# Other orders for the first two chunks of a cross network, with outer products added from PSUM

**Trace summary.** The page is one execution under the profiler, slowest core; times in us unless marked ns, Lnnn a source line. Parts: engine busy times, 40 slices in busy tenths (PEclk is TensorE's granted clock), DMA queues, the critical chain, the costliest instruction groups (busy, mean ns, idle before and its releaser), DMA issues.

```text
span 2443.2 us, 46467 instructions
## 1 busy us (share of the span) xinstructions
PE 2357.8 (97%) x11709; PEld 2059.9 (84%) x11709; DVE 1915.5 (78%) x5381; ACT 572.5 (23%) x1448; POOL 1443.9 (59%) x1041
## 2 busy tenths in 40 slices
PE   0799999999999999999999999999999999999999
PEld 0688888888888888888887888888888888888886
DVE  5577777777888777888887888788887888888884
ACT  4222222222222222222223111111111111111111
POOL 7488876788768887676667444344443444434440
PEclk9899999999999999999999999999999999999999
DMA  6343333433444334444446321222212212122110
GB/s 174 79 95 80 86 79 80 89 81 86 89 100 91 82 86 89 100 104 106 98 101 162 89 55 44 52 51 45 55 44 52 53 44 55 44 52 53 43 41 1
DMA packets 429819, 183.84 MB, mean 75 GB/s; under 512 B 148473, under 2 KB 427354, under 8 KB 429763
## 3 DMA queue, kind: packets, MB, share of 16 engines
q1 hardware_dynamic: 424771, 182.00, 32.6%
q0 software_dynamic: 4992, 1.29, 0.5%
HBM read 160.06 MB, written 23.10 MB: 75 GB/s over the span
## 4 chain that ended last, share of the span: by engine, by line
PE 93%; POOL 2%; DMA 2%; issue 1%; DVE 1%; SPq 1%; ACT 0%; DVEq 0%; ACTq 0%; POOLq 0%
PE y_ps L1204 18%; PE y_ps L1205 18%; PE y_ps L1207 18%; PE y_ps L1206 18%; PE zo_ps L1188 9%; PE zo_ps L1189 4%; PE z_ps L1178 3%; PE z_ps L1179 2%; POOL area L376 1%; DMA area<-w_dram 1%; POOL po_lo L380 1%; PE zo_ps L1190 1%; SPq L421 0%; PE xa_ps L1161 0%; PE y_ps L1333 0%
## 5 line engine op out<-in xcount | busy, mean ns | idle before, releaser
L1041 DVE SCALAR_TENSOR_TENSOR acc<-y_ps,x,acc 128x200 f32<-128x200 f32 x4736 | 1649.9, 417 | 416.3 <-PE y_ps L1207 400.6
L1204 PE MATMUL y_ps<-w_hi,hT 128*128 128x500 f32 (+1 forms) x2048 | 800.3, 391 | 4.2 <-DMA w_st<-w_stack 2.8
L1205 PE MATMUL y_ps<-w_hi,hT 128*128 128x500 f32 (+1 forms) x2048 | 787.4, 384 | 0.0
L1207 PE MATMUL y_ps<-w_st,hT 126*128 126x500 f32 (+1 forms) x2048 | 786.7, 384 | 0.0
L1206 PE MATMUL y_ps<-w_lo,hT 128*128 128x500 f32 (+1 forms) x2048 | 785.4, 383 | 0.0
L639 POOL TENSOR_TENSOR hT<-h_raw,hT 128x128 fp32r<-128x128 f32 x127 | 59.0, 465 | 747.9 <-ACT hT L835 747.9
L1204 PEld LDWEIGHTS y_ps<-w_hi,hT 128*128 128x128 f32 x2048 | 390.0, 190 | 69.3 <-issue 3.2
L1207 PEld LDWEIGHTS y_ps<-w_st,hT 126*128 126x128 f32 x2048 | 385.9, 188 | 70.3
L1206 PEld LDWEIGHTS y_ps<-w_lo,hT 128*128 128x128 f32 x2048 | 385.5, 188 | 70.0
L1205 PEld LDWEIGHTS y_ps<-w_hi,hT 128*128 128x128 f32 x2048 | 390.0, 190 | 57.9
L380 POOL TENSOR_TENSOR po_lo<-area,po_hi 128x1280 fp32r<-128x1280 f32 x128 | 382.3, 2987 | 43.3 <-ACT po_hi L842 42.7
(11 more groups left out here) (117 smaller groups left out, 1431.3 us busy)
## 6 DMA issues: line engine op xcount, KB each, us to landing
area<-z_turned SPq DMA_DIRECT2D x384, 175.5 KB
area<-x_turned SPq DMA_DIRECT2D x63, 409.5 KB
z_turned<-z_turn SPq DMA_DIRECT2D x512, 28.0 KB, 1.6
h_raw<-z_turned SPq DMA_DIRECT2D x127, 64.0 KB
h_raw<-z_turned SPq DMA_DIRECT2D x381, 21.0 KB
area<-w_dram SPq DMA_DIRECT2D x38, 200.0 KB, 4.1
near_out<-x_turned SPq DMA_DIRECT2D x128, 58.5 KB
area<-z_turned SPq DMA_DIRECT2D x128, 58.5 KB
```

The costliest lines, as they stand in the source:

```text
L1041: nc.vector.scalar_tensor_tensor(out=to, in0=part, scalar=scale, in1=to if f >= 2 else zo_sb[:, u, f * O:(f + 1) * O], op0=ALU.mult, op1=A ...
L1204: nc.tensor.matmul(y, hT[:, u, 0, :], w_hi[:, cols], start=True, stop=False)
L1205: nc.tensor.matmul(y, hT[:, u, 1, :], w_hi[:, cols], start=False, stop=False)
L1207: nc.tensor.matmul(y, hT[0:RS, u, 2, :], w_st[0:RS, cols], start=False, stop=True).then_inc(y_done, 1)
```

**Timings so far.**

| | before |
|---|---|
| median of 3 runs | 2448.37 us (2444.32 to 2448.71) |
| time of the profiled execution | 2444.93 us |
| its span in the profile | 2443.2 us |
| PE matmul busy | 2357.8 us, 97% |
| DVE busy | 1915.5 us, 78% |
| POOL busy | 1443.9 us, 59% |
| ACT busy | 572.5 us, 23% |
| PE's share of the chain that ended last | 93% |

**Reference program.**

```python
x0 = x                                   # (512, 39, 16)
h = x
for W, b in ((W0, b0), (W1, b1), (W2, b2)):   # W: (200, 39, 39 or 200)
    z = einsum('bfd,bgd,ofg->bod', x0, h, W) + b[None, :, None]
    h = relu(z)
    xs.append(h)
z = sum(concatenate(xs, axis=1), axis=2)      # (512, 600)
h = relu(concatenate([z, dense_ctx], axis=1) @ W_top1 + b_top1)
h = relu(h @ W_top2 + b_top2)
y = h @ W_top3
```

**Change tried.**

- The 24 and 12 turns of the identity on PE are gone, and with them PE's wait for `pairs_blank`.
- For the first two chunks `take_zo` on ACT is gone: a new `add_zo` on DVE adds the two halves of the outer products from PSUM into `acc`. For chunk 0 this and the closing sum (`finish_z`) come in step 1.
- On PE `outer(0)` moves from step 0, half 12, to step 1, half 2, and `outer(1)` from half 6 to half 8 of step 1; `layer0(2)` moves from half 14 to 10 of step 0, `layer0(3)` to the start of step 1.
- POOL, ACT and DVE get orders to match; ACT's `take_chunk(5)` now stands ahead of `relu12(0)`.

```diff
--- before.py
+++ after.py
@@ -48,7 +48,6 @@
 NFLY = 4
 LATE = 2
 HEAD = 4
-WARM = 24
 EARLY = list(range(27, 32)) + list(range(43, 58))
 assert len(EARLY) == NG
 
@@ -666,19 +665,19 @@
                 gather(0, f)
             sum0(0)
             rest0(pool, nc.gpsimd, 1)
-            product_out(pool, nc.gpsimd, 0, 0)
             product0(pool, nc.gpsimd, 2)
-            rest_out(pool, nc.gpsimd, 0, 0)
             sum0(1)
             rest0(pool, nc.gpsimd, 2)
             product0(pool, nc.gpsimd, 3)
-            hidden_lo(1, 1)
-            product_out(pool, nc.gpsimd, 1, 1)
+            product_out(pool, nc.gpsimd, 0, 0)
             sum0(2)
             rest0(pool, nc.gpsimd, 3)
-            rest_out(pool, nc.gpsimd, 1, 1)
+            hidden_lo(1, 1)
+            rest_out(pool, nc.gpsimd, 0, 0)
+            product_out(pool, nc.gpsimd, 1, 1)
             product0(pool, nc.gpsimd, 4)
             sum0(3)
+            rest_out(pool, nc.gpsimd, 1, 1)
             rest0(pool, nc.gpsimd, 4)
             steps = 11
             for c in range(1, NCH - 1):
@@ -901,32 +900,30 @@
             take_x0(0, 0, 0)
             product_hi_first(0)
             product_hi_first(1)
-            take_near(2, 0)
             take_z0(0)
             relu0(0)
             hidden_hi_first()
+            take_near(2, 0)
             take_chunk(3)
             product_hi(1, 1)
             take_near(3, 1)
             take_chunk(4)
             take_z0(1)
             relu0(1)
-            pairs_hi(0, 0)
+            product_hi(2, 0)
             take_near(4, 0)
-            product_hi(2, 0)
-            take_x0(1, 1, 1)
-            hidden_hi(1, 1)
-            take_zo(0, 0)
             take_z0(2)
             relu0(2)
             product_hi(3, 1)
-            pairs_hi(1, 1)
-            relu12(0)
+            pairs_hi(0, 0)
+            take_x0(1, 1, 1)
+            hidden_hi(1, 1)
             take_chunk(5)
             take_z0(3)
             relu0(3)
+            pairs_hi(1, 1)
             product_hi(4, 0)
-            take_zo(1, 1)
+            relu12(0)
             for c in range(1, NCH - 2):
                 step1(c)
 
@@ -1041,39 +1038,46 @@
                         nc.vector.scalar_tensor_tensor(
                             out=to, in0=part, scalar=scale, in1=to if f >= 2 else zo_sb[:, u, f * O:(f + 1) * O],
                             op0=ALU.mult, op1=ALU.add).then_inc(summed, 1)
-                    if k == NU - 1 and q:
+                    if k == NU - 1 and q and not (late and n == 0):
                         finish_z(n, u, F * n0 + done[second, F - 1])
                     between(2 * pos + q)
 
             def finish_z(n, u, done):
                 dve.wait_ge(summed, done)
                 wait(dve, z1_relu, n)
-                if isinstance(n, int) and n < LATE:
-                    dve.wait_ge(zo_copied, n + 1)
-                    for part in (0, 1):
-                        nc.vector.tensor_tensor(acc[:, u, part, :], acc[:, u, part, :], zo_sb[:, u, part * O:(part + 1) * O],
-                                                ALU.add).then_inc(zo_added, 1)
-                    dve.wait_ge(zo_added, 2 * n + 2)
                 nc.vector.tensor_tensor(z1_sum[:], acc[:, u, 0, :], acc[:, u, 1, :], ALU.add).then_inc(z_done, 1)
+
+            def add_zo(n, done):
+                dve.wait_ge(zo_mm, n + 1)
+                dve.wait_ge(summed, done)
+                nc.vector.tensor_tensor(acc[:, n, 0, :], zo_ps[:, 0:O], acc[:, n, 0, :], ALU.add).then_inc(zo_added, 1)
+                nc.vector.tensor_tensor(acc[:, n, 1, :], zo_ps[:, O:2 * O], acc[:, n, 1, :], ALU.add).then_inc(zo_copied, 1)
+                dve.wait_ge(zo_added, n + 1)
+                dve.wait_ge(zo_copied, n + 1)
 
             def step1(c, u):
                 def between(q):
                     if isinstance(c, int) and c < LATE:
                         if (c, q) == (0, 3):
                             z0_add(1)
-                        if (c, q) == (0, 5):
+                        if (c, q) == (0, 4):
                             turn0(1, 1)
-                        if (c, q) == (0, 13):
+                        if (c, q) == (0, 9):
                             z0_add(2)
+                        if (c, q) == (0, 11):
+                            turn0(2, 0)
                         if (c, q) == (1, 0):
-                            turn0(2, 0)
+                            z0_add(3)
+                        if (c, q) == (1, 1):
+                            add_zo(0, F)
+                            finish_z(0, 0, F)
                         if (c, q) == (1, 2):
-                            z0_add(3)
-                        if (c, q) == (1, 4):
                             turn0(3, 1)
-                        if (c, q) == (1, 6):
+                        if (c, q) == (1, 5):
                             turn1(0, 0)
-                        if (c, q) == (1, 9):
+                        if (c, q) == (1, 7):
+                            add_zo(1, F + 4 * UNIT)
+                        if (c, q) == (1, 10):
                             z0_add(4)
                         if (c, q) == (1, 12):
                             turn0(4, 0)
@@ -1216,17 +1220,17 @@
                             layer0(1)
                         if (c, q) == (0, 6):
                             turn_x0(4, 0)
-                        if (c, q) == (0, 12):
+                        if (c, q) == (0, 10):
+                            layer0(2)
+                        if (c, q) == (1, 0):
+                            layer0(3)
+                        if (c, q) == (1, 2):
                             outer(0)
-                        if (c, q) == (0, 14):
-                            layer0(2)
-                        if (c, q) == (1, 1):
+                        if (c, q) == (1, 4):
                             turn_x0(5, 1)
-                        if (c, q) == (1, 3):
-                            layer0(3)
-                        if (c, q) == (1, 6):
+                        if (c, q) == (1, 8):
                             outer(1)
-                        if (c, q) == (1, 10):
+                        if (c, q) == (1, 11):
                             layer0(4)
                         if (c, q) == (1, 14):
                             outer(2)
@@ -1268,12 +1272,6 @@
                         outer(n + 1)
                     unit_half(n, u, ALONE, q)
 
-            def keep_warm(count):
-                for _ in range(count):
-                    transpose(spare_ps[:, 0:P], ident[:])
-
-            pe.wait_ge(pairs_blank, 2)
-            keep_warm(WARM)
             turn_x0(0, 0)
             pe.wait_ge(x0_four, 1)
             for t in range(NT):
@@ -1283,7 +1281,6 @@
                     turned.then_inc(far0_turned, 1)
             turn_x0(1, 1)
             turn_x0(2, 0)
-            keep_warm(WARM // 2)
             pe.wait_ge(w0_done, 1)
             layer0(0)
             pe.wait_ge(z0_relu, 1)
```

**Predicted.** PE was taken to bound the kernel (busy 97% of the span, 93% of the chain). Waits 12.3 + clock 4 + opening 1 - new costs 2.5 = 14.8 us gained, so 2433.6 us, range 2428 to 2441.

**Outcome.** The edit saved 0.5% of the run time.

The changed kernel takes 2435.68 us (median of 5 runs, 2432.70 to 2437.44) against 2447.33 us before (median of 5, 2444.32 to 2448.71). The ratio is 0.995, 95% interval 0.9937 to 0.9963: 11.65 us less. The profiled execution took 2437.44 us with a span of 2435.7 us; the profiled one of before had 2443.2 us. That is 7.5 us for this one pair; the medians are the measure. The interval of the ratio stands for a gain of 9.1 to 15.4 us. The five runs of either kernel spread over some 4.5 us, and 29 further runs of the kernel before, taken beside the experiments, over 11.4 us (2439.71 to 2451.16), so differences of a few us between kernels are not told from the medians alone.

The account below looks back on a forecast made before the run.

Parts of the forecast that it names:

- both waits go: 12.3 us of gain: PE's early waits, 8.2 us in step 1 for chunk 5's window and 4.1 us for outer(0), both vanish: 12.3 us.
- 4 us back from the clock: PE runs at the lower clock after each wait; without the waits, an estimated 4 us of work time returns.
- the additions matter through the order alone: DVE's two additions from zo_sb, 5.06 us before the closing sum, overlap POOL's work; only their place in the order counts.
- the opening gains 1 us net: Opening: no turns (about 1.7 us) and earlier take of z0, against layer0(0) at half speed (about 2 us): net 1 us.
- new costs: 2.5 us: POOL's dense order may delay chunk 1's hidden rows, outer(1), outer(2); chunk 5's far rows wait in DMA queue: 2.5 us.
- what PE gains there lasts: PE's gain in the first 160 us should last to the end, as PE has no large gap afterwards.

**Why the prediction was right.**

Right was the time (2433.6 us forecast, 2435.68 measured; a gain of 14.8 us forecast, 11.65 measured against 2447.33 before). But the sum was made of PE's waits, and that is not how the time was won, so the close agreement is in part luck.

- **Main cause.** How far ahead PE could be at the end of the opening was set by when POOL had the outer products of chunk 2, the third chunk, for which PE waits at outer(2) in both kernels (1.61 and 1.56 us). Before, DVE's two additions (5.06 us) and closing sum (2.12 us) of chunk 0 stood ahead of its turn of z0 of chunk 2, at 110.12 us; the store, the loads and POOL's products hang on it. After, the turn stands at 90.00 us, the products start at 112.12 instead of 123.33 us, and outer(2) starts 11.24 us earlier (122.53 against 133.77 us). With the additions read from PSUM and ACT's copies gone, which shortens this chain, but the old order, the kernel before took 2439.18 us (before 2445.50). With only the turn and the window of chunk 5 made earlier it took 2439.22 us. These two gains of 6.3 us would add up to about the whole, but they don't add: in the changed kernel with the addition put back to SBUF 9.85 us of gain stayed (2434.76 against 2444.61 us), which the intervals do not tell from the whole. Both shorten one chain, and in the changed kernel it is the new order that does it.
- **Step "both waits go: 12.3 us of gain".** Both went, but as a way to count it failed. With the window of chunk 5 alone made early, the wait of 8.2 us was gone and the time was 2448.49 against 2445.50 us, no gain: PE waited 9.27 us instead of 1.61 us at outer(2). The sum came out because the same change also moved the turn. The wait of 4.1 us for outer(0) was not taken out by itself.
- **Step "4 us back from the clock".** About right. From layer0(1) to the start of outer(2) PE takes 45.21 us instead of 56.57 us (77.32 to 122.53, and 77.20 to 133.77): 11.36 us less. Waits are 13.91 us of it before (4.12, 8.18, 1.61) and 5.98 us after (4.42, 1.56), 7.93 us less. The other 3.43 us are matmuls that ran faster (PE busy 39.23 instead of 42.66 us): the granted clock was 0.93 and 0.99 from 80 to 120 us, not 0.83 and 0.74.
- **Step "the additions matter through the order alone".** True of the new order, where putting them back to SBUF cost nothing that can be measured (2434.76 us), but not of the kernel before: read from PSUM, in the old order, they were worth 6.3 us. They were seen to overlap POOL's work, but what the overlap cost was missed. With both operands in SBUF the two took 2.10 and 3.03 us and each ended 0.22 us behind an instruction of POOL; reading one operand from PSUM they took 0.37 and 0.35 us while POOL worked. By the Trainium skill, "SBUF — State Buffer", section "Who interferes with whom", a DVE instruction with two SBUF inputs contends with a GpSimd instruction that reads SBUF; the traces agree (5.06 us against 0.72 us for the pair). In the new order it matters little, as the store for outer(2) no longer stands behind the additions.
- **Step "the opening gains 1 us net".** y started 0.95 us earlier, but PE stayed at the lower clock until 76.5 instead of 75.2 us, and layer0(1) came 0.12 us later: no gain. Other profiled executions bear it out: layer0(1) started at 76.67 to 77.20 us in the four of kernels with the turns and the old order, and at 76.22 to 77.32 us in the three without turns. The earlier take of z0 did win, and the missing turns took it back: the changed kernel with the 24 and 12 turns of the identity put back reached outer(2) 2.00 us earlier and took 2432.11 us, which by the times alone is not told from 2435.68 us, but is by the trace.
- **Step "new costs: 2.5 us".** The kinds were right, the wait for the hidden rows of chunk 1 was larger, 4.42 us by itself. It did not cost that much: with POOL's order swapped so that it fell to 2.92 us, outer(2) came no earlier (122.83 us): POOL then waited 2.16 us instead of 0.28 for the DMA to bring its data.
- **Step "what PE gains there lasts".** Mostly. In the two profiled executions the lead is 11.24 us at outer(2) and 10.77 us at the start of the next outer product (154.13 and 143.36 us). It is 9.16 us one outer product later, and still 9.16 us at 309.79 and 300.63 us. After a wait of 1.99 us, to 143.36 us, the changed kernel ran 144 to 148 us at a mean granted clock of 0.61, while the kernel before ran the same work at 1.00 after a wait of 2.12 us; PE had no other wait there, so this took the 1.6 us. From 692 to 1359 us the lead falls to 7.46 us, which is what it is at the end; that loss of 1.7 us is not traced to a cause. The medians of five runs differ by 11.65 us.

**What to carry to other kernels.**

A wait that is removed is worth only what the next thing that the engine must wait for allows: look from each wait to the point further on where all orders meet again, and ask which chain ends last there. Here a small wait of 1.6 us at outer(2) was the sign that waits in front of it could be slack: the 8.2 us for the window, taken out alone, brought nothing. When a DVE instruction stands ahead of a store that others wait for, put the store's producer first, and look whether the instruction is longer than its like elsewhere: it may be waiting for POOL.

**What the runs showed of the hardware.**

- DVE against POOL: `tensor_tensor` of 128x200 f32 with both operands in SBUF took 0.35 to 0.37 us where POOL was idle. Started while POOL ran a `tensor_tensor`, it ended 0.22 us behind the end of POOL's instruction: 2.10, 3.03 and 2.12 us in the kernel before, 1.28 us where less of POOL's instruction was left. With one operand in PSUM it took 0.35 to 0.37 us in both cases.
- TensorE's granted clock can be missing from the record. In the changed kernel, 64 to 68 us:

```profile
64.00:68.00 4.00, 3.99 (x14) 3.60 (x14) 0.19 (x1) 0.00 (x0) 0.00 (x0) 1.00 0.41 122
```

The column says 1.00, but 14 matmuls filled the 4 us, in pairs of

```profile
65.05 0.58 PE L1182 MATMUL z_ps<-w,p_hi 117*128 117x400 f32 x1
65.43 0.37 PE L1183 MATMUL z_ps<-w,p_lo 117*128 117x200 f32 x1
```

which are 0.36 and 0.26 us at 77.60 us in the same kernel. Duration is the safer reading at the start of a kernel: it shows that layer0(0) ran at the lower of the two levels, 1.2 GHz, with no turns of the identity ahead of it. The Trainium skill, "TensorE: Matmul & The Clock Gate", section "Seeing it yourself", warns that these clock events have been seen to be unreliable; this trace agrees.
- The turns of the identity do bring the clock up: with them the first matmuls on y took 0.40 us, without them 0.62 us, although PE had waited 1.23 and 0.95 us in between in both kernels. After a wait of 3.30 us, in the kernel before, they took 0.62 us in spite of the turns.
